# Graph network, first layer: sums three groups later and the softmax split among the groups

## What was changed

The sums run ten groups behind the scores (LAG = 7 + 3) instead of seven. The softmax of a superstep is cut into `distances`, `scan_tiles`, `scan_ends` and `subtract_maxima` on VectorE, with `turn_scores`, `turn_ends`, `turn_carries` and `turn_back` on TensorE, and these are placed within groups 0 and 1 of the next superstep (distances at its own group 6). All that softmax and TensorE exchange lies in bank 7, so the banks 2 and 3 of the expansion are free of it; the second sums move from banks 6 and 7 into the rest of banks 4 and 5, and the span's products into bank 6. `alpha` has two buffers. Splitting (`split`) is done for groups 0 to 3 and then 4 to 6, and `rescale`, `stage0`, `divide0` and `finish0` have a group each. The first expansion of a superstep no longer waits for ex_ready. The extra span at the start falls away (NS spans instead of NS + 1). The core of the diff:

```diff
+LAG = PIECE + 3
...
-        alpha = sb("alpha", [P, ST])
+        alpha = sb("alpha", [P, 2, ST])
...
+                def layer0(i, q):
+
+                    weighed, closed = superstep(i, q, 1), superstep(i, q, 2)
                     for k in range(PIECE):
...
+                        c = q * PIECE + k
+                        new, next_, old = group(i, c, 0), group(i, c, LAG - 1), group(i, c, LAG + 1)
+                        soft, spans = weighed is not None, FEW_ and closed is not None
+                        if soft and k == 1:
+                            scan_ends(weighed)
+                        marked = mark(*next_) if next_ else None
+                        if new:
+                            locate(i * BODY + c + 2, c)
+                        if soft and k == 2:
+                            eng.wait_ge(ex_ready, after(weighed + 1))
+                            split((q - 1) % 2, 0, 4)
+                        if next_:
+                            weigh(*next_, marked)
+                        if soft and k == 4:
+                            rescale(weighed, i, q)
+                        regs = window_bases(eng, old[0] * BODY + old[1], G) if old else None
+                        if new:
+                            multiply(i, c)
+                        if soft and k == 0:
+                            scan_tiles(weighed)
+                        if soft and k == 1:
+                            subtract_maxima(weighed)
+                        if spans and k == 5:
+                            divide0(closed, bank[6])
+                        if old:
+                            accumulate(0, *old, mm2, C, EP, regs)
+                        if spans and k == 3:
+                            stage0(closed)
+                        if soft and k == 3:
+                            split((q - 1) % 2, 4, PIECE)
+                        if spans and k == 6:
+                            finish0(closed)
+                        if new and k == 6:
+                            distances(2 * i + q, i, q)
...
+                def softmax(s_, p):
+                    when(sxa, 4 * s_ + 4, eng, "act")
+                    a.activation(fac[:, :], bank[7][:, 256:257], ACT.Exp)
+                    a.activation(ex[:, p, :], bank[7][:, 2 * P + 8:2 * P + 8 + ST], ACT.Exp).then_inc(ex_ready, 1)
...
+                def layer0(i, q):
+                    weighed, closed = superstep(i, q, 1), superstep(i, q, 2)
                     for k in range(PIECE):
...
-                            if k == 0:
-                                when(ex_ready, after(2 * i + q), eng, "pe")
-                            expand(i, q * PIECE + k)
...
+                        c = q * PIECE + k
+                        soft, due = weighed is not None, group(i, c, LAG)
+                        if group(i, c, 0):
+                            expand(i, c)
+                        if group(i, c, -1):
+                            transpose(i * BODY + c + 1, c + 1)
+                        if soft and k == 0:
+                            turn_scores(weighed, (q - 1) % 2)
+                        if soft and k == 1:
+                            turn_carries(weighed)
+                        if FEW_ and closed is not None and k == 4:
+                            span(closed, bank[6])
+                        if due:
+                            at = due[1] % PIECE * TB
+                            sums(0, *due, onehot2, ring, S, lambda j: (dp[:, at + j].rearrange("p a e -> p (a e)"), OH2))
+                        if soft and k == 0:
+                            turn_ends(weighed)
+                        if soft and k == 1:
+                            turn_back(weighed)
```

More of the change, by code:

```diff
@@ L49 @@
 FN0_ANY = -(-N // FW0)
-W0 = FEW[1]
 TILES = -(-N // P)
+LAG = PIECE + 3
 CHUNKS = [(k, min(TILES, k + TB)) for k in range(0, TILES, TB)]
@@ L171, in program @@
         wr = sb("wr", [P, 2, ST])
-        base_w0 = sb("base_w0", [1, NS + 1], i32)
+        base_w0 = sb("base_w0", [1, NS], i32)
         den_sel = sb("den_sel", [EP, P])
@@ L369, in all_spans, with group, superstep, supersteps @@
                 one(j, min(j * FW0, N - FW0))
[L371 to L377, removed]
+        def group(i, c, lag):
+            j, e = before(i, c, lag)
+            return (j, e) if not isinstance(j, int) or 0 <= j * BODY + e < NB else None
+        def superstep(i, q, lag):
+            s_ = 2 * i + q - lag
+            return s_ if not isinstance(s_, int) or 0 <= s_ < NS else None
+        def supersteps(eng, one, t=None, per=0):
+            for q in range(3):
+                one(0, q)
+            with eng.Fori(1, IT - 1) as i:
+                with t.loop(i, IT - 2, per, 1) if t else nullcontext():
+                    one(i, 1)
+                    one(i, 2)
+            for q in range(1, 4):
+                one(IT - 1, q)
         @block.vector
@@ L391, in _ @@
             v.tensor_scalar(base_w[:, 0:FN_FEW + 1], base_f[:, 0:NT:2 * TB], float(N - FW), None, ALU.min)
-            v.tensor_scalar(base_w0[:, 1:], base_f[:, 0:NT:ST], float(N - FW0), None, ALU.min)
-            v.memset(base_w0[:, 0:1], N - FW0)
+            v.tensor_scalar(base_w0[:, :], base_f[:, 0:NT:ST], float(N - FW0), None, ALU.min)
             v.memset(eps_c[:, :], EPS)
@@ L423, in run @@
                 t.n = links
+                FEW_ = G == TB
                 for k in range(NW):
@@ L515, in run @@
                 FN = FN_FEW if FEW_ else FN_ANY
-                FN0 = NS + 1 if FEW_ else FN0_ANY
+                FN0 = NS if FEW_ else FN0_ANY
                 REUSE = 3 if FEW_ else 2
-                if FEW_:
-                    v.memset(fa0, 0.0)
-                    v.memset(fd0[0:EP, :], 1.0).then_inc(fin0["st"], 1)
                 def link(ins):
@@ L555, in mark, with weigh @@
                     return t.up()
-                def weigh(c, p, marked):
+                def weigh(i, c, marked):
                     eng.wait_ge(ch, marked)
-                    b = c % PIECE
+                    p, b = c // PIECE, c % PIECE
                     v.tensor_tensor(S[:, c % 2], OH2[:, c % 2], ex[:, p, b * TB:(b + 1) * TB].unsqueeze(2).to_broadcast([P, TB, W]),
@@ L574, in split, with second_sums @@
                         eng.wait_ge(ch, t.up())
+                def second_sums(l, c):
+                    if l:
+                        return bank[6 + c % 2]
+                    return bank[4 + c % 2][:, 2 * FW:] if FEW_ else bank[6]
                 def accumulate(l, i, c, done, acc2, part2, regs=None):
@@ L585, in accumulate, with distances @@
                         if acc2 is not None:
-                            v.tensor_tensor(acc2[0:part2, at], acc2[0:part2, at], bank[6 + c % 2][0:part2, w * W:(w + 1) * W], ALU.add)
+                            v.tensor_tensor(acc2[0:part2, at], acc2[0:part2, at], second_sums(l, c)[0:part2, w * W:(w + 1) * W], ALU.add)
                         v.tensor_tensor(acc[:, at], acc[:, at], bank[4 + c % 2][:, w * W:(w + 1) * W], ALU.add).then_inc(added[l], 1)
-                def softmax(i, q):
+                def distances(s_, i, q):
                     p = q % 2
@@ L606, in softmax, with scan_tiles @@
                     v.tensor_copy(row[0:1, 4, 0:1], tail[:, :])
-                    eng.wait_ge(sxa, 4 * (2 * i + q) + 1)
-                    v.tensor_copy(al_t[:, :], bank[2][0:ST, 0:P]).then_inc(ch, 1)
+                def scan_tiles(s_):
+                    eng.wait_ge(sxa, 4 * s_ + 1)
+                    v.tensor_copy(al_t[:, :], bank[7][0:ST, 0:P]).then_inc(ch, 1)
                     eng.wait_ge(ch, t.up())
@@ L612, in softmax, with scan_ends @@
                                          op0=ALU.add, op1=ALU.max).then_inc(sxb, 1)
-                    eng.wait_ge(sxa, 4 * (2 * i + q) + 2)
-                    v.tensor_tensor_scan(out=row[0:1, 4, 1:ST + 1], data0=row[0:1, 0, 0:ST], data1=bank[2][0:1, 128:128 + ST],
+                def scan_ends(s_):
+                    eng.wait_ge(sxa, 4 * s_ + 2)
+                    v.tensor_tensor_scan(out=row[0:1, 4, 1:ST + 1], data0=row[0:1, 0, 0:ST], data1=bank[7][0:1, 128:128 + ST],
                                          initial=tail[:, :], op0=ALU.add, op1=ALU.max)
                     v.tensor_tensor_scan(out=row[0:1, 5, 0:ST][:, ::-1], data0=row[0:1, 1, 0:ST][:, ::-1],
-                                         data1=bank[2][0:1, 192:192 + ST][:, ::-1], initial=-BIG, op0=ALU.add, op1=ALU.max).then_inc(ch, 1)
+                                         data1=bank[7][0:1, 192:192 + ST][:, ::-1], initial=-BIG, op0=ALU.add, op1=ALU.max).then_inc(ch, 1)
                     eng.wait_ge(ch, t.up())
@@ L621, in softmax, with subtract_maxima @@
                     v.tensor_copy(tail[:, :], row[0:1, 4, ST:ST + 1]).then_inc(sxb, 1)
-                    eng.wait_ge(sxa, 4 * (2 * i + q) + 3)
-                    v.tensor_copy(cin[:, :], bank[3][0:ST, 0:2]).then_inc(ch, 1)
+                def subtract_maxima(s_):
```

(102 more changed lines are left out.)

## The program it belongs to

```python
q = q_all[dst]
k = k_all[src] + e
v = v_all[src] + e
alpha = (q * k).sum(-1) * scale
amax = jax.ops.segment_max(alpha, dst, num_segments=N)
ex = jnp.exp(alpha - amax[dst])
denom = jax.ops.segment_sum(ex, dst, num_segments=N)
w = ex / denom[dst]
agg = jax.ops.segment_sum(v * w[:, None], dst, num_segments=N)
out = agg + x @ Wskip.T + bskip
h = jax.nn.relu(out)
```

## Where the time went without the edit

| | us |
|---|---|
| median of three runs | 8774.94 (8770.49 to 8775.21) |
| the profiled execution | 8772.86 |
| its span in the profile | 8771.0 |
| TensorE busy (matmul) | 6728.7, 77% |
| GpSimd busy | 6161.6, 70% |
| VectorE busy | 3970.1, 45% |
| ScalarE busy | 1728.7, 20% |

### Profiler output for the unedited kernel

How to read it: one execution, slowest core, us unless ns; L and a number is a source line. 1 busy time by engine, 2 the same in 40 slices (tenths; PEclk the granted TensorE clock), 3 DMA queues, 4 the chain that set the end, 5 groups by cost and what they waited for, 6 DMA issues and landing times.

```text
span 8771.0 us, 173309 instructions
## 1 busy us (share of the span) xinstructions
PE 6728.7 (77%) x30594; PEld 5293.7 (60%) x30594; DVE 3970.1 (45%) x16294; ACT 1728.7 (20%) x5910; POOL 6161.6 (70%) x6457
## 2 busy tenths in 40 slices
PE   4677777777777777777775666666666999999999
PEld 2466666666655555555554444444445888888887
DVE  5566666666664333333333333333333444444444
ACT  0333333333331000000000011111101222222222
POOL 2466666666637777777776777777776777777776
PEclk9999999999995555555555555555555555555555
DMA  2222222222222222222222222222222222222222
GB/s 67 58 59 59 59 61 59 60 60 60 60 56 79 64 64 64 63 63 63 63 63 62 70 71 70 70 70 70 70 70 67 80 79 79 79 80 79 79 79 72
DMA packets 553273, 592.25 MB, mean 68 GB/s; under 512 B 251073, under 2 KB 436407, under 8 KB 552600
## 3 DMA queue, kind: packets, MB, share of 16 engines
q0 software_dynamic: 206336, 422.99, 17.6%
q1 hardware_dynamic: 249304, 117.10, 5.3%
q10 hardware_dynamic: 96960, 46.41, 2.1%
HBM read 524.46 MB, written 61.32 MB: 67 GB/s over the span
## 4 chain that ended last, share of the span: by engine, by line
PE 39%; POOL 25%; issue 16%; DVE 10%; DMA 5%; DVEq 3%; SPq 1%; ACT 1%; POOLq 0%; ACTq 0%
PE bank L1338 39%; POOL ring L964 25%; DMA ring<-h_table,idx 4%; DVEq L292 1%; DVE U L655 1%; DVEq L365 1%; DVE U L548 1%; DVE U L573 1%; SPq L977 1%; DVE S L491 1%; DVE U L571 1%; DVE U L547 0%; DVE S L561 0%; DMA u_table<-CD 0%; DVE U L656 0%
## 5 line engine op out<-in xcount | busy, mean ns | idle before, releaser
L964 POOL DMA_INDIRECT ring<-h_table,idx x4836 | 4625.3, 956 | 2071.1 <-issue 1623.6
L1338 PE MATMUL bank<-S,ring 128*128 128x32 f32 x12920 | 3592.4, 407 | 542.3 <-DMA ring<-h_table,idx 416.9
L1338 PEld LDWEIGHTS bank<-S,ring 128*128 128x128 f32 x12920 | 3059.5, 320 | 1047.2 <-issue 811.6
L964 POOL DMA_INDIRECT ring<-a_table,idx x1612 | 1535.1, 952 | 514.0 <-issue 511.6
L1258 ACT ACTIVATE U<-U,eps_c 64x1 f32<-64x1 f32 x606 | 178.4, 294 | 3572.1 <-DVE U L792 3565.7
L1338 PE MATMUL bank<-S,CD 64*128 64x128 f32 x3224 | 835.1, 437 | 10.9 <-DMA S<-b_table 10.8
L1338 PEld LDWEIGHTS bank<-S,CD 64*128 64x128 f32 x3224 | 716.9, 325 | 90.3 <-issue 77.4
L1338 PE MATMUL bank<-S,ones 128*1 128x32 f32 x3224 | 426.4, 224 | 437.8 <-DMA ring<-h_table,idx 386.8
L491 DVE TENSOR_TENSOR S<-iota,dloc 128x128 f32<-128x128 f32 (+1 forms) x1615 | 469.8, 291 | 410.1 <-issue 228.7
L1196 ACT ACTIVATE U<-U 128x139 f32<-128x139 f32 x1624 | 496.3, 307 | 726.8 <-DVE U L548 726.8
L1338 PE MATMUL bank<-S,U 128*33 128x32 bf16 x1624 | 337.1, 208 | 202.3 <-DVE S L561 155.0
(11 more groups left out here) (218 smaller groups left out, 6885.2 us busy)
## 6 DMA issues: line engine op xcount, KB each, us to landing
ring<-h_table,idx POOLq DMA_INDIRECT x4836
CD<-in_ea_rows SPq DMA_DIRECT2D x403, 64.0 KB
ring<-a_table,idx POOLq DMA_INDIRECT x1612
U<-u_table SPq DMA_DIRECT2D x1218, 8.7 KB
xh_table<-U ACTq DMA_DIRECT2D x202, 64.0 KB
U<-xh_table SPq DMA_DIRECT2D x202, 64.0 KB
U<-in_ea_cols SPq DMA_DIRECT2D x58, 154.0 KB
ea_rows<-in_ea_cols SPq DMA_DIRECT2D x58, 154.0 KB
```

The source lines that it names most:

```text
L964: g.indirect_dma_start(out=ring[:, c, j, :], out_offset=None, in_=tables[l][:, :], in_offset=bass.IndirectOffsetOnAxis(ap=idx[:, p, k:k + ...
L1338: return nc.tensor.matmul(to, l_, r_, start=start, stop=stop)
```

## A guess before measuring

GpSimd's gathers, 35.4 us per superstep, were to bound the first layer; a period of 36.6 us in place of 40.2 saves 3.6 us in each of 58 supersteps, 207 us, giving 8568 us, range 8495 to 8650.

## Timing with the edit

Change in run time: -3.0%.

| | us | against the kernel before |
|---|---|---|
| before, same chip | 8774.53 (8770.49 to 8775.21) | |
| changed | 8506.38 (8505.91 to 8506.95) | ratio 0.9695, 95% interval 0.9679 to 0.9712 |
| changed, span of the profiled execution | 8505.0 | 8771.0 before |

A forecast was written before the change was run, and what follows sets the result against it.

The forecast's parts named there:

- the bound named: First layer after the change: GpSimd bounds next, its 28 gathers per superstep taking 35.4 us.
- 40.2 us for a superstep: First layer before the change: two supersteps of seven groups take 80.3 us, 40.2 each.
- The work stays the same.: First layer: the change only moves the softmax exchange between groups, removing about 9.2 us of TensorE's idle time per superstep.
- The period of 36.6 us: First layer's new superstep period, about 1.2 over the gathers' floor; 3.6 us saved in each of 58 supersteps, 207 us.
- the surcharge: The about 1.2 us per superstep put on the gathers' 35.4 us; without it the kernel would take about 8500 us.
- four groups of room in the ring: Ring of 14 groups less a lag of 10 leaves GpSimd about four groups, enough to hide unevenness from it.
- the coupled engines: VectorE and TensorE, coupled within about a group, not balancing perfectly; VectorE 26.0 us busy plus roughly 5 for register loads and handoffs.
- The loop's turn: Stretch of issue time on VectorE in the first layer, 2.88 us and more, once in two supersteps.
- The way to the other side: Four exchanges each queue behind a group's matmuls, 1.2 us more: superstep 41.4 us, kernel 8845 us; chance of slower 0.06.
- filling and draining: Expected to stay about as before, outside the 207 us saved over 58 supersteps.

## Looking back

### Why the prediction was right or wrong

The forecast was 8568 us, range 8495 to 8650; the kernel took 8506.38 us, in the range and 62 us under its centre. The direction and the bound named were right. Main cause of the outcome: the first layer's superstep was held above GpSimd's own pace, about 35.4 us for 28 gathers, by a softmax exchange in which TensorE and VectorE waited for each other; split among the next superstep's groups, the exchange no longer stops them, and GpSimd, freed of its waits for ring slots, runs without a gap. The mean period fell from 39.9 to 35.1 us, and 57 x 4.75 = 271 us is the whole gain. Three numbers show it. With the changed kernel's TensorE loaded again to nearly its old busy time, by doing its bf16 products six times over, it still took only 8517.71 us, so moving the exchange is enough for about 252 of the 268 us. With everything else of the change kept and the exchange put back whole, the kernel took 8624.47 us, 118 more. With a quarter of the first layer's gathers left out, the changed kernel fell to 8405.19 us, so the gathers were its bound.

Point by point:

- **What bounds before and after.** The forecast took 40.2 us for a superstep from two of them, and put the gathers at 35.4 us, from 0.965 us each and 0.30 between two. Between the fifth and the fifty-third exponential the periods are 40.0 us before and 35.4 us after, and a gather of the changed kernel, 0.960 us, comes every 1.265 us. The floor was right. (The means over all 57 periods, 39.9 and 35.1, include the shorter ones at the layer's start and end.)
- **"The work stays the same."** This step failed. The change also puts a group's four bf16 products ahead of its float32 ones where they alternated, and the same matmuls then take 1.96 us in place of 2.71; TensorE's busy time fell from 31.0 to 25.9 us per superstep. Put into the kernel before alone, this order gave 8620.03 us, 152 us of gain. The diff showed the order and the forecast priced it at nothing.
- **That omission hardly moved the total.** The two parts overlap, since both work on the same 4.8 us above the gathers. With the changed kernel's bf16 products done six times over, which takes TensorE back to 30.1 busy us per superstep, it took 8517.71 us, 11 more than without, and GpSimd still had no gap over 0.3 us; the 11 us go with slightly longer gathers, 0.966 us against 0.960. The stand-in adds the time in one piece and is 0.9 us short of the old 31.0, so a small share of the order in the final time stays open. That the unpriced term cost the forecast nothing was luck: it fell on slack which the other part had already taken.
- **The period of 36.6 us, "about 1.2 over the gathers' floor".** This term was mis-sized, and it explains the 62 us: it comes to 1.2 x 58 = 70 us, and measured, the surcharge is nothing, 35.4 us against a floor of 35.4. The rest is small: a superstep before of 40.0 and not 40.2 us, and the layer's start and end. The forecast itself gave the value without the surcharge, about 8500 us. It counted four groups of room in the ring and said that they hide unevenness, and then charged 1.2 us for it. GpSimd waits at most 0.3 us at a time; with a quarter of the gathers gone the coupled engines run at 33.4 us, under the floor. Room is needed for that: with one group of it in place of four the kernel took 9232.14 us.
- **The loop's turn** (2.88 us and more of issue time on VectorE) was charged as part of the coupled engines' time. It is still there: the exponentials of the changed kernel come 33 and 38 us apart in turns. GpSimd does not feel it.
- **The way to the other side**, each of the four exchanges queued behind a group's matmuls for 1.2 us more, did not lengthen the period: TensorE's waits for VectorE's scan and for the subtracted maxima are 63 and 41 us in 1800, and GpSimd's queue has no gap from them. The clock stayed at 1.00 in the first layer in every kernel's window.
- **No loss behind the layer.** The forecast left filling and draining as before, and the following layers run as they did: the last layer's gathers start 270.6 us earlier and last as long, to 3 us; behind the last of them about 8 us are given back.

### What to carry to other kernels

Where one engine's queue has a nearly fixed price per item, multiply it out first: that product, 35.4 to 35.7 us from the trace of the kernel before (0.965 or 0.971 us a gather, by the stretch taken, and 0.30 to 0.31 between two), was the new period of 35.4 us to 0.3 us, and a reordering can give no more than the distance to it. Here the ring ahead of that engine had four groups of room, 16 gathers, and the unevenness of the rest cost nothing while its own average, 33.4 us, lay under the floor; with one group of room the kernel lost 726 us. So charge nothing for unevenness only where the room covers it, and check the room before you take it away. Read a diff for the order of matmuls too: the new order alone gave 152 us, the moved exchange about 252, and both together 268, as both eat the same slack.

### What the runs showed of the hardware

Alternating matmuls of two kinds is dear. Twelve matmuls of a group, four bf16 with 33 columns of weights and eight float32 with 128, took 2.71 us alternating and 1.96 us grouped, at the granted clock 1.00. It is not the types alone: in the second layer, at clock 0.50, the products with one column of weights and those with 128 are both float32, and grouping them took TensorE's busy time in 200 us from 149.11 to 121.79 with the same 161 gathers in it (the ends of matmuls are modelled). There it brought no time: GpSimd issued the same number of gathers in the window. That the two kinds lie in separate banks is not enough to cause it: with the banks left as they were and only the order changed, the first layer's busy time per superstep fell from 31.0 to 26.2 us. But where the kinds alternate here, their banks alternate too, so the runs do not part the one from the other. What in the array or its weight loads costs the time was not shown.

A gather of 128 rows, issued by GpSimd, was 0.944 to 0.947 us busy in the median of all layers in every kernel, but its mean in the first layer went from 0.960 us in the changed kernel over 0.971 in the kernel before to 0.986 in the kernel before with the new order alone. What lengthens some of them was not shown.

The bracketed wait of a starved engine can name another than the cause: in the changed kernel TensorE stands 3.76 us for a window load that is late because the load queue ahead of it stands until a gather has landed. The chain of waits, not the waits view, tells it.
